# A recurrent residual stack on one core: identity from counts, early rows apart, h in two buffers, and a reordered turn between the passes

**Trace summary.** One profiled execution on the slowest core, in us unless ns is written; L12 is line 12 of the kernel. 1 busy time (PEld: TensorE's weight loads), 2 busy tenths in 40 slices (PEclk: granted clock), 3 DMA queues, 4 the chain that ended last, 5 costly groups with the idle time before them and its releaser, 6 DMA issues.

```text
span 1412.2 us, 60203 instructions
## 1 busy us (share of the span) xinstructions
PE 1314.3 (93%) x23836; PEld 1161.7 (82%) x23836; DVE 1132.9 (80%) x8292; ACT 618.7 (44%) x2734; POOL 0.4 (0%) x5
## 2 busy tenths in 40 slices
PE   7999999999999999999979999999999999986543
PEld 7888888888888988888868888888888888875443
DVE  4898888888888888888948878888787888878775
ACT  2444444444444444443414444444444445443332
POOL 0000000000000000000000000000000000000000
PEclk7999999999999999988989999999999999996555
DMA  3554120010101001100110010010101001010000
GB/s 95 166 179 148 62 100 3 19 48 11 48 10 48 11 10 55 40 3 10 40 60 17 10 62 10 19 46 10 55 10 47 25 19 53 10 54 10 9 3 9
DMA packets 30630, 58.04 MB, mean 41 GB/s; under 512 B 3384, under 2 KB 13452, under 8 KB 29580
## 3 DMA queue, kind: packets, MB, share of 16 engines
q1 hardware_dynamic: 29908, 54.03, 11.2%
q10 hardware_dynamic: 440, 0.17, 0.1%
HBM read 34.73 MB, written 19.46 MB: 38 GB/s over the span
## 4 chain that ended last, share of the span: by engine, by line
PE 84%; DVE 10%; ACT 3%; issue 1%; DMA 1%; ACTq 0%; SPq 0%; DVEq 0%
PE z_half L584 32%; PE down L584 19%; PE up L584 19%; PE bulk L584 7%; PE z_rnn L584 7%; ACT cell L956 2%; DVE zs L1195 2%; DVE h_seq L1219 2%; ACT tanh_c L963 1%; DVE prod L1201 1%; DVE o_scaled L1212 1%; DVE h L1224 1%; DVE cell L1207 1%; DVE h L1220 1%; DMA rows<-in_L_cond_sb_dram 0%
## 5 line engine op out<-in xcount | busy, mean ns | idle before, releaser
L584 PEld LDWEIGHTS z_half<-h,wh 128*128 128x128 f16 x16320 | 480.7, 97 | 158.2 <-DVE h L1224 97.8
L584 PE MATMUL z_half<-h,wh 128*128 128x16 f16 x16320 | 492.9, 170 | 71.0 <-DVE h L1224 69.0
L956 ACT ACTIVATE cell<-zs 128x32 f32<-128x32 f32 x1020 | 217.4, 229 | 567.9 <-DVE zs L1195 567.9
L1195 DVE TENSOR_REDUCE zs<-z_half 128x32 f32<-128x64 f32 x1020 | 215.2, 225 | 158.5 <-PE z_half L584 154.7
L584 PE MATMUL up<-x,up_w 128*128 128x256 f32 x1152 | 311.5, 393 | 0.0
L584 PE MATMUL down<-hid,down_w 128*128 128x256 f32 x1152 | 311.1, 393 | 0.0
L963 ACT ACTIVATE tanh_c<-cell 128x8 f32<-128x8 f32 x1024 | 213.6, 209 | 166.5 <-DVE cell L1207 126.4
L584 PEld LDWEIGHTS up<-x,up_w 128*128 128x128 f32 x1152 | 206.3, 191 | 21.4
L584 PEld LDWEIGHTS down<-hid,down_w 128*128 128x128 f32 x1152 | 205.9, 191 | 21.3
L1201 DVE SCALAR_TENSOR_TENSOR prod<-cell 128x16 f32<-128x16 f32 x1024 | 176.3, 172 | 51.0 <-ACT cell L956 4.0
L1224 DVE TENSOR_TENSOR h<-h_seq,h 128x8 f16<-128x8 f32 x1024 | 170.9, 167 | 9.6 <-DVE h L1220 0.7
(11 more groups left out here) (188 smaller groups left out, 721.7 us busy)
## 6 DMA issues: line engine op xcount, KB each, us to landing
expert_out<-y SPq DMA_DIRECT2D x36, 256.0 KB, 2.0
x_products<-y SPq DMA_DIRECT2D x30, 256.0 KB, 2.2
wh<-expert_out SPq DMA_DIRECT2D x28, 256.0 KB, 5.7
xz<-x_products SPq DMA_DIRECT2D x6, 1024.0 KB, 5.0
up_w<-in_L_cond_ew_dram SPq DMA_DIRECT2D x4, 1024.0 KB, 7.7
down_w<-in_L_cond_ew_dram SPq DMA_DIRECT2D x4, 1024.0 KB, 7.9
x_rows<-in_x_dram SPq DMA_DIRECT2D x16, 128.0 KB
wx<-in_L_cond_Wx_dram SPq DMA_DIRECT2D x2, 1024.0 KB, 7.7
```

Of the source, the lines that this page charges most:

```text
L584: return nc.tensor.matmul(out_ap, lhsT, rhs, start=start, stop=stop, skip_group_check=True)
L956: nc.scalar.activation(cell[:, m, 1:1 + GATES].rearrange("p g b -> p (g b)"), zs[:, m].rearrange("p g b -> p (g b)"), ACT.Tanh, scale=gate ...
L1195: nc.vector.reduce_sum(zs[:, m], z_of(slot, m).rearrange("p g a b -> p g b a"), AX_X).then_inc(zs_ready, 1)
```

**Starting point.**

| | us |
|---|---|
| median of 3 runs | 1410.42 (1409.4 to 1414.86) |
| the profiled execution, its own time | 1413.98 |
| its span | 1412.2 |
| TensorE busy (matmul) | 1314.3 (93%) |
| VectorE busy | 1132.9 (80%) |
| ScalarE busy | 618.7 (44%) |

**Task.**

```python
z = xz_t + prev_h @ Wh                      # LSTM (layers 0 and 3)
i, f, o, g = sigmoid(ai), sigmoid(af), sigmoid(ao), tanh(ag)
next_c = f * prev_c + i * g
next_h = o * tanh(next_c)

next_h = tanh(xp_t + prev_h @ Wh)           # RNN (layer 1)

gate_logits = gate_in @ gate_w + gate_b     # layer 2; gate_in: means over tokens
# scaled and shifted by silu(time_cond) @ time_w + time_b, softmax, the best 2 of 4
y = gelu(context_c @ ew1[e] + eb1[e]) @ ew2[e] + eb2[e]
out = out + w_be[:, e][:, None, None] * mask[e][None, :, None] * y
return out + shared

x = x + L0(x);  x = x + L1(x);  x = x + L2(x);  x = x + L3(x)
```

**Patch.** The identity is built on VectorE from a count and its transpose instead of through DRAM; the bias rows are split into early and late ones; block 0 of x is loaded from ScalarE's queue and taken from PSUM by ScalarE; block 1's transposes move ahead of the first step. In a step h16 has two buffers, the RNN's sum stands after the high part of h of half 0, o_scaled of half 1 ahead of the new cell of half 1, and the wait on o_ready is gone. Between the passes, the logits of the sums are multiplied at step T - 1 in another bank, the loads of expert outputs stand ahead of the last stores, the residual's last piece is added after the weighting, and the products there are split (5, 6) in place of (2, 4, 5).

```diff
-MIDDLE_ROOMS = (2, 4, 5)
-WARM_PRODUCTS = 12
+ROOM_LAST = 3
+MIDDLE_ROOMS = (5, 6)
+WARM_PRODUCTS = 10
...
+        if u == T - 1:
+            return ROOM_LAST
+        if u in (0, SECOND):
+            return 0
...
+    EARLY_ROWS = (("L0_b", GATES * HALVES), ("cond", B * HALVES), ("L1_b", HALVES))
+    LATE_ROWS = (("L3_b", GATES * HALVES), ("eb1", E * TILES), ("sb1", TILES), ("eb2", E * HALVES), ("sb2", HALVES))
...
-            load_x(0)
...
-            for s in range(DRAIN, SECOND):
-                store_experts(s)
...
             load_expert(0, E)
             load_weighted(0)
+            for u in range(DRAIN, SECOND):
+                store_experts(u)
...
-                                last = mm(zp[:, gate], w16[:, a, k, c:c + P], h16[:, k].rearrange("p a b -> p (a b)"),
+                                last = mm(zp[:, gate], w16[:, a, k, c:c + P], h16[:, (step - 1) % 2, k].rearrange("p a b -> p (a b)"),
...
-            pe.wait_ge(rows_in, 16 * 8)
-            pe.wait_ge(ident_in, 16)
-            nc.tensor.transpose(up_ps[0][:, 0:NROWS], rows[0:NROWS, :], ident[0:NROWS, 0:NROWS]).then_inc(vec_ps, 1)
+            pe.wait_ge(early_rows_in, 16 * len(EARLY_ROWS))
+            pe.wait_ge(ident_ready, 4)
+            vec_bank = down_ps[:, VEC_AT:VEC_AT + NROWS]
+            nc.tensor.transpose(vec_bank[:, 0:NEARLY], early_rows[0:NEARLY, :], ident[0:NEARLY, 0:NEARLY]).then_inc(vec_ps, 1)
             transposes(0, up_ps[1])
...
+            pe.wait_ge(late_rows_in, 16 * len(LATE_ROWS))
+            late = NROWS - NEARLY
+            nc.tensor.transpose(vec_bank[:, NEARLY:NROWS], late_rows[0:late, :], ident[0:late, 0:late]).then_inc(vec_ps, 1)
...
-                if fill == 0:
+                if fill == 1:
+                    pe.wait_ge(vec_ready, 2)
                     max_row(1)
-                if fill == 1:
+                    transposes(1, up_ps[0])
...
+            logits = bulk[1][0:B, 0:E]
+
+            def logits_of_sums():
+                pe.wait_ge(span_w_ready, 4)
+                pe.wait_ge(sums_ready, 1)
+                pe.wait_ge(last_sums_ready, 3)
...
+                if s == T - 1:
+                    pe.wait_ge(h0_copied, 1)
+                    logits_of_sums()
...
-            logits = z1[0:B, 0:E]
-            pe.wait_ge(rnn_zs_ready, T)
-            pe.wait_ge(span_w_ready, 4)
-            pe.wait_ge(sums_ready, 1)
-            pe.wait_ge(last_sums_ready, 3)
...
-            expert_products(T)
             pe.wait_ge(rnn_tanh, T)
...
             last.then_inc(logits_ps, 1)
-            expert_products(T + 1)
-
-            pe.wait_ge(h0_copied, 1)
+            expert_products(DRAIN)
+
+            pe.wait_ge(logits_taken, 1)
...
-            expert_products(T + 2)
+            expert_products(DRAIN + 1)
...
-            act.wait_ge(seed_ready, 1)
-            act.dma_start(ident_dram, seed[:]).then_inc(seed_out, 16)
...
+            for name, _ in EARLY_ROWS:
+                load_row(name, early_rows, ROWS[name], early_rows_in)
+            for j in range(XTILES):
+                half = B // XTILES
+                act.dma_start(x_rows[:, j, :], x[half * j:half * (j + 1), 0:BLOCK, :]).then_inc(x_in, 16)
+            for name, _ in LATE_ROWS:
+                load_row(name, late_rows, ROWS[name] - NEARLY, late_rows_in)
...
                 dve.wait_ge(cell_tanh, HALVES * step + m + 1)
-                dve.wait_ge(o_ready, HALVES * step + m + 1)
                 nc.vector.tensor_tensor(h_seq[:, slot, m], o_scaled[:, m], tanh_c[:, m], ALU.mult).then_inc(h_parts, 1)
-                nc.vector.tensor_tensor(h16[:, m, 0], o_scaled[:, m], tanh_c[:, m], ALU.mult).then_inc(h_parts, 1)
+                nc.vector.tensor_tensor(h16[:, step % 2, m, 0], o_scaled[:, m], tanh_c[:, m], ALU.mult).then_inc(h_parts, 1)
...
                 output_gate(0)
                 new_cell(step, 0)
                 gate_products(step, 1)
+                output_gate(1)
+
+                new_cell(step, 1)
+                h_high(step, slot, 0)
                 if rnn is not None:
                     rnn_sum(*rnn)
-                new_cell(step, 1)
-                h_high(step, slot, 0)
-                output_gate(1)
+
                 h_low(step, slot, 0)
                 h_high(step, slot, 1)
+                h_low(step, slot, 1)
                 if rnn is not None:
                     rnn_high(*rnn)
-                h_low(step, slot, 1)
-                if rnn is not None:
                     rnn_low(*rnn)
...
-            nc.vector.memset(seed[:, 1:P + 1], 0.0)
-            nc.vector.memset(seed[:, 0:1], 1.0).then_inc(seed_ready, 1)
...
+            nc.vector.memset(ident[:], 0.0).then_inc(ident_zero, 1)
+            nc.vector.memset(count_up[:, 0:1], 0.0).then_inc(counted, 1)
+            width, steps = 1, 1
+            while width < side:
+                dve.wait_ge(counted, steps)
+                nc.vector.tensor_scalar(count_up[:, width:2 * width], count_up[:, 0:width], float(width), None,
+                                        ALU.add).then_inc(counted, 1)
+                width, steps = 2 * width, steps + 1
+            dve.wait_ge(counted, steps)
+            nc.vector.transpose(place_of[:], count_up[:]).then_inc(counted, 1)
+            dve.wait_ge(counted, steps + 1)
+            dve.wait_ge(ident_zero, 1)
+            for q in range(4):
+                square = slice(q * side, (q + 1) * side)
+                nc.vector.tensor_tensor(ident[square, square], count_up[square, :], place_of[square, :],
+                                        ALU.is_equal).then_inc(ident_ready, 1)
...
-            end_x1(BLOCKS - 1, 1)
...
+            def add_shared(k):
+                nc.vector.tensor_tensor(first[:, :, k, :], y_back[E][:, :, k, :], x1[:, 0:BLOCK, k, :],
+                                        ALU.add).then_inc(x2_base, 1)
+
             dve.wait_ge(y_loaded[E], 16)
-            nc.vector.tensor_tensor(first.rearrange(flat), y_back[E].rearrange(flat), x1[:, 0:BLOCK].rearrange(flat),
-                                    ALU.add).then_inc(x2_base, 1)
+            add_shared(0)
...
+                if k == 1:
+                    add_shared(1)
...
+            start_x1(BLOCKS - 1, 1)
+            end_x1(BLOCKS - 1, 1)
...
```

More of the change, by code:

```diff
@@ L129, in other_products @@
             slot = u % BLOCK
-            return 2 * (slot % LAID == LAID - 1) + (slot % LAID == RNN_LAG) + 3 * (first_h3_at(u) is not None)
+            return 2 * (slot % LAID == LAID - 1) + (slot % LAID == RNN_LAG) + (first_h3_at(u) is not None)
         slot = (u - SECOND) % BLOCK
@@ L156, in cond_residual_kernel @@
     filled_in = []
-    xT_unit[1] = place(2, ("x", 1, 0, 0))
+    xT_unit[1] = -3
     for n in range(1, BLOCKS):
@@ L163, in cond_residual_kernel @@
                 for k in range(HALVES):
-                    xT_in[xT_unit[n] + 1 + k].append((n, k))
+                    if n > 1:
+                        xT_in[xT_unit[n] + 1 + k].append((n, k))
                 unit = max(unit, xT_unit[n] + 3)
@@ L218, in cond_residual_kernel @@
                for c in range(1, BLOCKS) for e, slot in ((0, LOAD_SLOT - 1), (E, LOAD_SHARED_SLOT)))
+    EARLY_ROWS = (("L0_b", GATES * HALVES), ("cond", B * HALVES), ("L1_b", HALVES))
+    LATE_ROWS = (("L3_b", GATES * HALVES), ("eb1", E * TILES), ("sb1", TILES), ("eb2", E * HALVES), ("sb2", HALVES))
     ROWS = {}
     at = 0
-    for name, rows_ in (("eb1", E * TILES), ("sb1", TILES), ("eb2", E * HALVES), ("sb2", HALVES),
-                        ("L0_b", GATES * HALVES), ("L1_b", HALVES), ("L3_b", GATES * HALVES), ("cond", B * HALVES)):
+    for name, rows_ in EARLY_ROWS + LATE_ROWS:
         ROWS[name] = at
@@ L226, in cond_residual_kernel @@
     NROWS = at
+    NEARLY = ROWS["L3_b"]
+    VEC_AT = 2 * TOK - P
     with ExitStack() as ctx:
@@ L246, in cond_residual_kernel @@
         down_w = sb("down_w", [P, NE, TILES, D])
-        rows = sb("rows", [P, P])
+        early_rows = sb("early_rows", [P, P])
+        late_rows = sb("late_rows", [P, P])
         vec = sb("vec", [P, P])
         half_b = sb("half_b", [P, 2, HALVES * GATES])
-        seed = sb("seed", [P, P + 1])
+        count_up = sb("count_up", [P, P // 4])
+        place_of = sb("place_of", [P, P // 4])
         gate_w_sb = sb("gate_w_sb", [P, 3 * HALVES, E])
@@ L334, in early_bank @@
             return early_banks[(EARLY_FILLS * (n - 1) + fill) % len(early_banks)]
-        ident_dram = nc.dram_tensor("ident_rows", [P, P + 1], F32, kind="Internal").ap()
         xz_dram = nc.dram_tensor("x_products", [BLOCKS, P, EARLY_FILLS, BANK], F32, kind="Internal").ap()
         y_dram = nc.dram_tensor("expert_out", [BLOCKS, 1 + NE, P, BANK], F32, kind="Internal").ap()
-        rows_in, x_in, wx_in, wh_in, w1_in, gate_params_in = (
-            sem(n) for n in ("rows_in", "x_in", "wx_in", "wh_in", "w1_in", "gate_params_in"))
+        early_rows_in, late_rows_in, x_in, wx_in, wh_in, w1_in, gate_params_in = (
```

(87 more changed lines are left out.)

6 lines of the change are left out of this document (3 added, 3 removed).

**Predicted.** It took three stretches as touched: the turn (TensorE idle, load behind a store), the start (waiting for rows), the step loop (closed by half 0's low part). Terms -11, -3, -2: 1410.4 - 16 = 1394 us, range 1384 to 1404.

**After the run.** Faster: a run takes 1.3% less time than it did.

The kernel after took 1393.09 us in the median (1392.21 to 1395.43), beside 1412.27 for the kernel before in the same comparison (1409.40 to 1414.86). The ratio is 0.9867, with a 95% interval of 0.9841 to 0.9894: 1.3% faster. One execution of those that follow, of 1478.36 us in the last experiment, ran at a granted clock of 0.81 and is left out of its ratio. The profiled spans are 1412.2 and 1392.0 us, 20.2 apart.

What follows compares the result with a forecast made beforehand.

Steps and rivals of the forecast that it cites:

- The turn: Between the two passes: loads ahead of the store, logits done early, no expert products ahead of the last logits; -11 us.
- the loads that stood behind a store: In the turn: first expert-output load issued at 717.55 only because it stands behind a store that left at 717.14.
- logits that stood behind expert products: In the turn: with sums' logits early and no expert products ahead, the gate chain starts near 707.5, not 710.10.
- TensorE's slow rate after idling: In the turn: with less idling the eight Wx products may take nearer 1.9 us than 3.75, worth 1 to 2 us.
- products ahead of the second step: Start of the second pass: no expert product stands ahead of its second step any more, worth 1 us.
- The reason for the loads: In the turn: loads of expert outputs placed ahead of the store, so the data is there long before the Wx products.
- the rest of the turn: Loads, early logits and the gate chain together: the Wx products start near 715 instead of 724.12, some 9 us earlier.
- The start: Kernel start: TensorE waited for rows until 12.00, weights' first half there at 8.5; identity and early rows no longer hold; -3 us.
- the next holder is the rest of x and Wh: Kernel start: once identity and three early rows no longer hold TensorE, it waits next for these; within the -3 us term.
- The steps: Step loop, closed by the low part of half 0; the RNN's sum fills o_scaled's gap; -2 us taken.
- some 510 steps change by about nothing: Step loop: half 1's new cell gains 0.02 us, its low part comes no later; -2 us taken over all steps.

Runs made afterwards that it cites:

- the last experiment: The kernel after with block 0 of x loaded from SyncE's queue ahead of the weights, not from ScalarE's: 1390.53, 1393.12 and 1397.45 us, ratio 0.9867.

**Why the prediction was right, and where its reasons were not.**

The main cause of the 1.3% is the turn between the two passes: from the last step of the first pass to the second step of the second it took 34.4 us before and 20.6 after, 13.8 of the 20.2 us between the profiled spans. And in the turn the largest part was a wait for data. In the kernel with nothing changed but that the loads of expert outputs stand ahead of the last stores, the turn fell from 30.52 to 22.39 us, and the kernel took 1407.58 us beside 1413.95.

**The turn: 11 us forecast, 13.8 measured.** The forecast named the loads that stood behind a store, logits that stood behind expert products, TensorE's slow rate after idling, and products ahead of the second step. All four were there, and their sum was 2.8 us too small. Against the kernel with the loads moved alone, the kernel after starts its gate chain 2.6 us earlier after the last step (the logits of the sums are done, and no expert product stands ahead of the last ones), and needs 0.7 instead of 2.4 us from the gate chain's end to the copy of the weights; TensorE's granted clock was 1.00 in that stretch, and 0.57 in the kernel with the loads moved alone. The second pass' first step takes 2.47 instead of 3.88 us, as no expert product stands in it. These parts are read from traces; they were not undone one by one.

**The reason for the loads was half wrong.** The forecast took their place ahead of the stores as what frees them. With the stores put back ahead in the kernel after, the turn took 18.12 us, as without: no store falls in the turn any more, because 508 expert products lie in the first pass instead of 484 (counted from the kernels' own schedules), and the evacuation went out of the turn with them. The wait was rightly found; forecast with the rest of the turn at 9 us, it measured 8.1 with the loads moved alone. In this kernel the new places of the products alone already remove it.

**The start: 3 us earlier forecast, 2.2 us later measured.** The step that failed is "the next holder is the rest of x and Wh", taken to be there soon. The diff issues x on ScalarE's queue at 2.07 us, behind 2 MB of weights issued on SyncE's from 0.73 us on, and x landed for 13.10. With x put ahead of the weights it was there at 7.49 and step 0 started at 30.06 us instead of 33.69. That is 1.5 us earlier than before the change, half of the forecast 3, since TensorE then waited for Wh until 10.18. The diff was read for what it took off the path, and not for what it moved back in line.

**The steps: 2 us forecast, 8.3 measured in the first pass.** The forecast was that some 510 steps change by about nothing. That holds for the ordinary ones (2.58 to 2.59 us in both) and for the new order: with the old order of the step and the waits on o_ready (VectorE's wait for its own o_scaled) back, the kernel took 1399.03 us, with the waits alone 1400.2. What was missed are the exceptions. VectorE's 33 stops of 0.1 to 0.4 us, with nothing to wait for, were gone. With the two waits a step put back 35 came again, and the kernel took 1400.2 us (1399.63 to 1400.38). In the same comparison the kernel after with only the stores put back ahead of the loads, which is as fast as the kernel after, took 1394.76 (1394.28 to 1395.99), about 5 us less. In the trace 5.1 us of the loss lie in the 35 steps with a stop. And TensorE's clock, at 0.50 around 637 us before, in the last block of the first pass, stayed at 1.00 there. One line of the change lets expert products into the eight steps of that block which also hold layer 3's first products, and the forecast did not weigh it; with the expert products taken out of those steps again the clock fell and the block grew by 3.5 us, of which the second pass gave 2.2 back. The first two blocks, which gained 3.3 us, have a slow-clock step each before (4.0 and 3.9 us; 0.50 from 40 to 44 us, 0.67 from 145 to 149) and none after; that was not tried alone.

**The second pass gained nothing, though the stops went.** Against the kernel before, the 11 steps that had a stop there gained 1.8 us, and the other steps lost 1.6. With the waits back the second pass is 3.5 us longer than after and 3.3 longer than before. Of these 3.3 us 0.9 are its stops, 19 instead of 11, four of which make its last block 1.0 us longer. The step's order is not the rest, since with the old order back the pass did not get shorter. The traces point to the end of the expert products, in the seventh of eight blocks, which took 84.1 us before, 84.9 after and 85.9 with the waits back. After, the products run out 6 steps earlier by the kernels' schedules (in the second pass' unit 196, not 202), TensorE has gaps, and its clock falls while layer 3's products still follow (steps of 2.75 us where they were 2.50). About the same steps before, and then after (columns: stretch, its length, busy time of each engine with instructions, TensorE's granted clock, DMA share, GB/s):

```profile
1240.00:1260.00 20.00, 20.00 (x320) 17.84 (x317) 14.22 (x106) 10.10 (x41) 0.00 (x0) 1.00 0.22 68
1260.00:1280.00 20.00, 12.98 (x271) 11.03 (x270) 17.12 (x112) 6.77 (x32) 0.00 (x0) 0.68 0.12 41
```

```profile
1220.00:1240.00 20.00, 15.17 (x262) 13.11 (x260) 13.90 (x110) 8.67 (x37) 0.00 (x0) 0.86 0.26 87
1240.00:1260.00 20.00, 10.08 (x260) 8.79 (x260) 17.07 (x112) 6.45 (x30) 0.00 (x0) 0.50 0.03 10
```

One run bears on it: with thirteen expert products fewer in the last block of the first pass they ran out 4 steps later than after, and the seventh block took 83.0 us instead of 84.9. But the clock falls before too, only later (0.50 from 1270 to 1290 us), and in the kernel with the loads moved alone, whose products run out as before, the block took 85.2 us instead of 84.1. So about 1 us there changes without the schedule, and how the loss of 1.6 us divides stays open.

So the forecast of 1394 us, beside 1393.09 measured, came out that close with luck. Of its terms, 11, 3 and 2 us, the turn's was 2.8 us too small, the start's 5.2 us too large and the steps' 6.6 us too small, so the start's miss and the steps' miss went in opposite directions. And the 16 us were taken from 1410.4 us, where the comparison has 1412.27.

In the kernel before, TensorE had gaps just ahead of each of these stretches at the slow clock: 6.59 us of idling in the turn, 0.94 of 2.00 us busy from 38 to 40 us, 4.93 of 6.00 from 631 to 637. The Trainium skill, TensorE: Matmul & The Clock Gate, section The HAM clock gate, says that the slow clock is the default and that activity releases it. The traces agree.

On the stops, the profile counts 60203 instructions before and with the waits back 60210, and 59186 after; and its DMA queue 14, kind "instruction", has 96 packets before and with the waits back, and 88 after. 1024 waits less are 8 packets less, so 128 instructions a packet. The traces show the same number once more. With VectorE's own instructions counted from zero in order of time, the waits included, 32 of the 33 stops before, all 35 with the waits back and all 40 with the old order too stand at a number that is 63 past a multiple of 128. And each of these stands one to five instructions behind one of the always fulfilled waits. In the kernel before, where such a 128th instruction comes ahead of its step's first wait, it is at most 2 ns later than usual. In the kernel after, 36 of them lie between o_scaled and the RNN's last part, in the middle of the chain, and none is more than 5 ns late. So in these traces a stop takes both, a 128th instruction and a wait instruction shortly ahead of it. That the waits are needed was also shown by putting them back; the rest is read from the traces.

The Trainium skill, CRC Debugging, section Comparing the Two Runs, names queue 14 as that of the sequencers' instruction refills. The Trainium skill, Vector Engine (DVE) Microarchitecture Reference, section Instruction fetch and dispatch, gives an instruction 64 bytes. By that figure the 0.79 MB in 96 packets, 8.2 KB each, are an estimated 128 instructions a packet, and the trace agrees. That a stop is a refill which comes late fits this and was only argued: no run moved a refill by itself, and in the kernel after the 88 packets come without a stop. Why a wait instruction makes the difference is open.

**What to carry to other kernels.**

At a turn between two stages, look first for a load that stands behind a store in one queue's program: in the kernel before, the two orders differed by 8 us in the turn, and a schedule that moves the store away does the same. In a chain of short steps, a wait that is always fulfilled is still an instruction; two of them in each of 512 steps cost 5 us, most of it in 35 steps, while a new order of the same work gave nothing. A mean over all steps hides that; two traces compared step by step show it. When a diff moves a load, ask what is now ahead of it, and when it empties steps of filler work, ask what the clock does to the steps behind them.

**What the runs showed of the hardware that was not expected.**

- VectorE stood 0.1 to 0.4 us with nothing to wait for, 33, 35 and 40 times in three kernels with two always fulfilled waits more a step, not once within its chain in the kernel without them. All but one of these stops stand at a 128th instruction of VectorE's own program, one to five instructions behind such a wait; in the kernel without the waits 36 such places in the chain came on time to within 5 ns.
- A load of 256 KB in two transfers, issued on ScalarE's queue at 2.07 us behind 2 MB issued on SyncE's from 0.73 us on, was there for 13.10 us; issued on SyncE's queue ahead of the weights, for 7.49.
- TensorE at 5.29 of 7.00 us busy, in steps without filler products, went from 1.00 to 0.50 of its clock. In the kernel before, where the same happened, two steps with a full load then took 4.0 us each, 1.4 more than ordinary ones, before the clock was back at 1.00.
